# Two waits and two signals in each fill of a pair of blurs, where there was one

**Profile.** How to read it: one execution, slowest core, us unless ns; L and a number is a source line. 1 busy time by engine, 2 the same in 40 slices (tenths; PEclk the granted TensorE clock), 3 DMA queues, 4 the chain that set the end, 5 groups by cost and what they waited for, 6 DMA issues and landing times. The chain is left out here.

```text
span 469.4 us, 15959 instructions
## 1 busy us (share of the span) xinstructions
PE 394.1 (84%) x7136; PEld 245.7 (52%) x7136; DVE 276.3 (59%) x459; ACT 241.5 (51%) x310; POOL 108.2 (23%) x134
## 2 busy tenths in 40 slices
PE   4758998887499999988899999939998889999980
PEld 1247882322289885134555555528773555555550
DVE  1697369576378889747744353465845654343453
ACT  1548258566543331143478888810103538888772
POOL 3050002122200000075027223110007513224211
PEclk9959999898999999989999999969999999999995
DMA  8860000000000000000000000000000000000004
GB/s 182 166 257 1 1 1 1 0 1 0 1 3 3 1 3 1 1 1 1 1 4 4 4 3 5 4 1 0 1 0 2 1 1 4 4 4 3 4 4 179
DMA packets 8239, 10.14 MB, mean 22 GB/s; under 512 B 5535, under 2 KB 6896, under 8 KB 8048
## 3 DMA queue, kind: packets, MB, share of 16 engines
q1 hardware_dynamic: 7152, 8.82, 6.8%
q10 hardware_dynamic: 1024, 0.36, 0.4%
HBM read 7.06 MB, written 2.11 MB: 20 GB/s over the span
## 5 line engine op out<-in xcount | busy, mean ns | idle before, releaser
L1074 ACT ACTIVATE g_wgt<-ps 128x1024 f32<-128x1024 f32 x128 | 124.1, 1021 | 39.6 <-PE ps L1065 39.6
L1088 PEld LDWEIGHTS ps<-g_wgt,g_xt 128*17 128x17 f32 x4096 | 58.8, 97 | 47.7 <-ACT g_wgt L1074 43.1
L1065 PE MATMUL ps<-g_diag,g_exponents 32*128 32x512 f32 x512 | 73.7, 638 | 9.0 <-ACT g_wgt L1074 5.2
L1088 PE MATMUL ps<-g_wgt,g_xt 128*17 128x64 f32 x4096 | 69.9, 220 | 2.6 <-DVE g_xt L1051 1.9
L1098 DVE STREAM_TRANSPOSE g_swung<-ps 128x512 f32<-128x512 f32 x32 | 23.0, 717 | 80.1 <-PE ps L1088 80.1
L1130 POOL TENSOR_TENSOR g_diag<-g_scl,hot 128x512 f32<-128x512 f32 x32 | 33.3, 1059 | 32.1 <-PE ps L1065 25.4
L1346 PE MATMUL ps<-high,wb 128*128 128x512 f32 x72 | 30.4, 423 | 8.1 <-DVE rest L1375 8.1
L470 PE MATMUL ps<-conv_img,projblk 128*32 128x512 f32 x256 | 35.5, 689 | 0.0
L527 ACT ACTIVATE biased<-ps,beta_o 128x512 f32<-128x512 f32 x32 | 24.7, 799 | 15.7 <-PE ps L470 15.7
L1065 PEld LDWEIGHTS ps<-g_diag,g_exponents 32*128 32x128 f32 x512 | 21.4, 182 | 19.2 <-ACT g_wgt L1074 8.1
L1346 PE MATMUL ps<-rest,wb 128*128 128x512 f32 x72 | 30.1, 418 | 0.0
(11 more groups left out here) (164 smaller groups left out, 640.0 us busy)
## 6 DMA issues: line engine op xcount, KB each, us to landing
x<-in_x SPq DMA_DIRECT2D x8, 256.0 KB, 7.0
x<-in_x SPq DMA_DIRECT2D x1, 2048.0 KB, 8.7
out<-pad_a SPq DMA_DIRECT2D x4, 512.0 KB, 3.9
windows<-band SPq DMA_DIRECT2D x4, 256.0 KB, 5.1
c_weight<-in_c_weight SPq DMA_DIRECT2D x1, 576.0 KB, 4.3
g_gband<-in_g_gband SPq DMA_DIRECT2D x2, 128.0 KB, 2.9
g_w<-in_g_w SPq DMA_DIRECT2D x2, 128.0 KB, 2.7
onehot<-in_onehot ACTq DMA_DIRECT2D x1, 128.0 KB
```

Source lines behind the costliest of these rows:

```text
L1065: mm = pe.matmul(ps[:, pair(2 * f + g // 2) + g % 2, :], gband[part, t, :], diag[r % 2][h][part].rearrange("p a n -> p (a n)"), start=True ...
L1074: act.activation(wgt[r % 2][h][:, t, parity].rearrange("p u a n -> p (u a n)"), ps[:, pair(n):pair(n) + 2, :].rearrange("p u n -> p (u n)" ...
L1088: mm = pe.matmul(ps[32 * j:32 * j + MX, O_BANK[h], 64 * cb:64 * cb + 64], xt[r + t][:, cb, 2 * j + h, :], wgt[r % 2][h][:, t, parity, :, 4 ...
```

**Old kernel.**

| what | value |
|---|---|
| time, median of 3 runs | 470.53 us (469.13 to 471.44) |
| the profiled execution's own time | 471.36 us |
| its span | 469.4 us |
| TensorE matmul busy | 394.1 us (84%) |
| TensorE weight load busy | 245.7 us (52%) |
| VectorE busy | 276.3 us (59%) |
| ScalarE busy | 241.5 us (51%) |
| GpSimd busy | 108.2 us (23%) |
| mean granted TensorE clock | 0.948 of full |

**Reference program.**

```python
def _forward(x, gauss_kernel, w1, b1, w2, b2):
    h = relu(einsum('bchw,co->bohw', x, w1) + b1)
    ks = relu(einsum('bohw,o->bhw', h, w2[:, 0]) + b2[0]) * 20.0 + 1.0
    sigma = ks / 3.0
    logits = -gauss_kernel / (2.0 * sigma[..., None, None] ** 2)
    wgt = exp(logits)
    wgt = wgt / sum(wgt, axis=(-2, -1), keepdims=True)
    ...
    low_freq[b, c, h, w] = sum_uv xp[b, c, h + u, w + v] * wgt[b, h, w, u, v]
    enhanced = x + low_freq
    return (enhanced - mean(enhanced)) / sqrt(var(enhanced) + 1e-05)
```

**Modification.** Within a fill the wait for `weight` is now made ahead of the first product, for the activation that read the first pair of banks, and again ahead of the third, for the one that read the second pair. (Where fill 0 and the first half of fill 1 write banks that are free, there is no wait.) `logit` is raised after the second product and after the fourth, and each activation waits for its own pair. GpSimd's count for the reuse of a diagonal is adapted to the doubled signals. No product, activation or tile changes.

```diff
@@ def pe_fill(pe, f):
         r, h, t = f // 4, f // 2 % 2, f % 2
         if t == 0:
             pe.wait_ge(diag_ready, 2 * r + h + 1)
-        if f >= 1:
-            pe.wait_ge(weight, 2 * f - 1)
         for g in range(4):
+            if f >= 1 and g % 2 == 0 and 2 * f + g // 2 >= 3:
+                pe.wait_ge(weight, 2 * f + g // 2 - 2)
             part = slice(32 * g, 32 * g + 32)
             mm = pe.matmul(ps[:, pair(2 * f + g // 2) + g % 2, :], gband[part, t, :],
                            diag[r % 2][h][part].rearrange("p a n -> p (a n)"), start=True, stop=True)
-        mm.then_inc(logit, 1)
+            if g % 2 == 1:
+                mm.then_inc(logit, 1)
 
     def act_weight(act, n):
         r, h, t, parity = n // 8, n // 4 % 2, n // 2 % 2, n % 2
-        act.wait_ge(logit, n // 2 + 1)
+        act.wait_ge(logit, n + 1)
@@ def pool_diag(pool, r, h):
         if r >= 2:
-            pool.wait_ge(logit, 4 * (r - 2) + 2 * h + 2)
+            pool.wait_ge(logit, 8 * (r - 2) + 4 * h + 4)
```

**Forecast.** The prediction took a ring of TensorE fills and ScalarE activations to bound the blurs, then TensorE's own work. A 4.5 us gain from smaller gaps less 1.5 us for waits inside fills gave 3 us less, 467.5 us, range 462 to 472.5.

**Outcome.** The kernel now needs 1.1% less time.

The changed kernel takes 464.45 us (median of 4 runs, 464.07 to 468.57) against 470.89 us for the kernel before on the same chip (4 runs): 6.4 us less, a ratio of 0.989 with a 95% interval of 0.985 to 0.993. The time lies in the range of the prediction, but the gain is twice the 3 us that were forecast. The profiled execution took 464.07 us (span 462.1 us).

A forecast was written before the change was run, and what follows sets the result against it.

The forecast's parts named there:

- The direction and the mechanism: Both blurs: the first half of a fill no longer waits for the closing activation; faster by over 0.5%, chance 0.52.
- the ring of fill and activation: Steady stretch of both blurs: fill 1.18 us, ScalarE's first weights 1.03 us, then next fill after 0.04 or 0.14 us.
- The gap ahead of a fill: TensorE's idle time between blur and next fill, 0.21 or 0.11 us: shrinks by about 0.08 us, 4.5 us over 56 fills.
- The prediction's own pace of TensorE: Steady blur steps after the change: 1.07 us from fill to blur and 1.09 us of blur, 2.16 us plus gaps.
- The wait for the diagonal: Ahead of some fills: issue takes 0.14 instead of 0.04 us; said to stay after the change.
- 9.0 us of idle time ahead of fills: TensorE's total idle time ahead of fills, taken as the bound on the gain.
- The wait inside a fill: Additional wait ahead of a fill's second half: delays it an estimated 0.02 to 0.03 us each, taking back 1.5 us.
- ScalarE does not become the limit: ScalarE's load, 124.1 us for 64 fills or 1.94 us each, was said not to set the pace.
- The split signal: Earlier signal to ScalarE within a fill: gives little, as products run side by side and end almost together.
- The strongest counter-case: Wait inside each of 64 fills costs 0.10 us: 6.4 us lost against 2 gained, 475 us; chance of slower 0.16.

**Why the prediction was right, and where its sizes were off.**

**The main cause.** Before the change a fill, its signal, the first exponential of ScalarE and the release of the next fill were one closed loop: 1.18 + 1.03 us, 0.02 us of issue between them and 0.04 or 0.14 us behind, 2.27 and 2.37 us a step, although TensorE's own fill and blur take 2.09 us. Splitting the wait lets the first half of a fill start while that exponential still runs, since its banks were read one activation earlier. Steps fell to 2.09 and 2.23 us in turn (in part of the first blur 2.19 and 2.14), 4.33 us for two instead of 4.65, and the two blurs became 8.8 us shorter in the profile. Halving the activation from the third band on, which leaves out half of those weights, gave steps of 2.09 us in the kernel before, with its single wait and signal untouched; the same cut in the changed kernel gave the same 2.09 us. This shows that the loop through ScalarE, and not how TensorE issues, was what was undone.

**The direction and the mechanism** were right: the ring of fill and activation is opened, and TensorE's own work sets the pace. By a remainder of 0.07 us a step ScalarE still holds it back; that is told below.

**The gap ahead of a fill** was the term mis-sized first. The prediction had it shrink by 0.08 us, since the wait for a diagonal and the start of the weights were thought to stay. It went from 0.21 and 0.11 us to an overlap of 0.07 us: 0.28 and 0.18 us off, 0.23 on average, 12.9 us over 56 fills. The prediction's own pace of TensorE, 1.07 + 1.09 = 2.16 us plus gaps, has the same fault: the blur and the next fill overlap, and the step is 2.09 us. The wait for the diagonal costs nothing once nothing holds TensorE back: with the short activation, steps with and without it are both 2.09 us. The extra 0.10 us showed only where TensorE stood waiting for the exponential at the same point; that the second semaphore is its cause was not tested by itself. Nor were the 9.0 us of idle time ahead of fills the upper bound of this term that they were taken for: it gave 12.9 us, since the busy times also overlap when no wait stands between them.

**The wait inside a fill** was put at 0.02 to 0.03 us of its own, 1.5 us in all, which no row of the trace gave. An additional wait there that was already met cost nothing (ratio 1.0002, 0.998 to 1.003). The split wait does cost 0.15 us in every second fill, 0.07 a fill or 4.2 us over 56, but because it is not yet met: ScalarE starts 1.17 us after the fill does, the exponential takes 1.03 us, and the second half of the next fill wants its banks just before it ends (the fill starts at 411.16, the exponential ends at 410.24 + 1.03 = 411.27, the third product starts at 411.32). A fill so delayed makes the next one start later, 2.23 us on, when the exponential is done: so the lateness comes every second step, or is shared, 0.05 and 0.10 us, where the steps are 2.19 and 2.14 us. It does not belong to the fills that also wait for a diagonal, which are every second one too: after stray long steps in the second blur it changes from the odd to the even fills (395.43 and 399.92 us, then 406.83 and 411.16 us). The sentence that ScalarE does not become the limit was thus half wrong. It is not full, but a looser ring through it still holds 0.07 us a step. The two corrected terms, 12.9 - 4.2 = 8.7 us, meet the 8.8 us by which the blurs shrank. The two errors, 8.4 and 2.7 us, were opposite, and that the range held owes something to this: by an estimate from these terms, the first corrected alone gives 470.9 - 12.9 + 1.5 = 459.5 us, below its lower end of 462 us.

**The split signal** was said to give little. Alone that holds: with two signals and one wait the kernel took 469.1 us against 469.9, two steps 4.58 us instead of 4.65. Next to the split wait it is worth more: with the waits split and one signal two steps took 4.50 us, with both 4.33. The parts add up to 0.15 + 0.07 = 0.22 us, both together make 0.32. With one signal at the end of a fill, the second half's lateness is passed on to ScalarE (it starts 1.35 us after the fill does) and comes back in the next fill, so that every one is late and a step is 2.25 us. With a signal after the first half ScalarE starts 1.17 us after the fill, late second half or not: fill at 411.16, activation at 412.33, as fill at 409.07 and activation at 410.24.

**From the blurs to the whole.** The medians fell by 6.4 us, the blurs of the profiled run by 8.8. Between the blurs that execution took 2.4 us more, at a mean granted clock of 0.91 instead of 0.93. In all seven profiles (the two kernels and the five variants of them) TensorE was granted half its speed, 1.2 instead of 2.4 GHz, after it had stood idle before the binary convolution. In three of the seven it fell to that level a second time while the engine was busy, just after a group of 18 small 128x2 products: in the changed kernel, with only the signal split, and with the short activations on the kernel before. In these three the convolution took 33.3 us from that group on, in the other four, with the same group, 31.8 us. So 1.5 us of the 2.4 are this second fall; the rest is 0.9 us between the last fill and the first small product. The fall goes with neither form of the wait (one of three profiles with split waits, two of four with the single wait); why it comes in some executions stays open, and one profile of each kernel cannot say whether the denser blurs make it likelier.

**The strongest counter-case**, 475 us because the wait inside the fill costs 0.10 us each, did not come true: a wait there that was already met cost nothing measurable, and the one that is not yet met costs 0.07 us a fill on average, against a gap that shrank by 0.23 us.

**What to carry to other kernels.**

When two engines hand buffers to each other in a ring, look in the chain of waits for the alternation of the two: the sum of the pieces, not either engine's load, is the pace, and a wait on the finest buffer that is really needed takes part of the work out of it. Split waits and signals together: a fine wait behind a coarse signal feeds its own lateness back (2.25 us a step here, against 2.16 us on average with both split). To learn beforehand what such a split can bring, shorten the other engine's work until the waits vanish and read the step time that is left.

**What the runs showed of the hardware.**

An instruction that was held at its wait costs more than the wait: the fill starts 0.04 us after the activation's end, 0.14 us after it where the fill also waits for a diagonal, and a product held inside a fill starts about 0.05 us after it. A fill whose wait was already met started 0.07 us before the blur ahead of it had ended, and such waits cost nothing (2.09 us a step with two of them or one). Four products on four groups of rows take 1.14 us together, and the first two are signalled 0.03 us ahead of the last. With its second half 0.15 us late such a fill takes 1.29 us, yet the signal of the first half is not delayed (1.17 us both times). Busy work does not keep the granted clock up in every execution: just after 18 products of 128x2 it fell to half in three of seven profiles, with no gap in TensorE's work, and those stretches took 1.5 us longer.
